# ScalarE waits for offsets ahead of its first pass over them, and the weight rows are loaded from ScalarE's queue

## The chip, the cores and the metric

The kernel runs on 1 core of a Trainium2 chip. The metric is the device time of the whole program in microseconds, as a median over runs. The engines are TensorE (PE), VectorE (DVE), ScalarE (ACT), GpSimd (POOL) and SyncE (SP), each with its own queue of instructions in program order; DMAs are issued from the queues of SP and ACT and run on 16 DMA engines.

## The reference, cut to what matters

The input x is (8, 32, 112, 112) in float32. Two residual blocks follow one another; the second one is a deformable convolution and fills most of the time.

```
x = x + _L0_conv_ref(_gn(x), ...)      # 3x3 conv, 1x1 conv, batch norm, clip at 0 and 255
x = x + _L1_conv_ref(_gn(x), ...)      # deformable conv:
    offset = conv2d(x, w_off, b_off)   # 18 offsets (dy, dx for 9 taps) per pixel
    for k in range(9):
        py = base_y + ki + off[:, k, 0];  px = base_x + kj + off[:, k, 1]
        samples.append(bilinear_sample(x_t, py, px))    # four neighbours, weights (1-wy)(1-wx), ...
    out = einsum('kbhwc,ock->bohw', sampled, weight) + bias
```

## The kernel before

The first stages normalise, convolve and write the normalised images (g1) and the offsets (l_scratch in the profile, `l_dram` in the code) to DRAM. The main stage then works through 29 **units** (DU = 29), each of two **halves** (HALVES = 2), so 58 steps t = 2 * unit + h and one to prepare ahead. For offsets below one pixel, bilinear sampling is a product of hats: `reach` (ScalarE) makes relu(-o), |o| and relu(o) from a buffer `o_back` of offsets, GpSimd (`complement`, `weigh`) multiplies y hats by x hats to 9 weights per tap for four images b (IB = 4), and SP stores those weights to DRAM (`store_weights`, `w_scratch` in the profile, two DMAs an image) and loads them again in another layout as `rows` (`load_rows`, four DMAs a step).

One step of TensorE is: three batches of sampling matmuls (`sample`, L1378), ten transposes of the next windows (`turn`, L1351), and then three times (JOBS = 3) a placing of rows by matmul (`place_hats`, L1366) followed by a third of the deformable convolution (`convolve_samples`, L1388). ScalarE and VectorE share the copies out of PSUM. On ScalarE these are `copy_samples` (L832), `copy_turned` (L842, L843) and `copy_hats` (L837); with each copy of hats goes one `reach` (L815) for the unit three ahead. TensorE can't place job j + 1 before the hats of job j are copied, nor the first third of a convolution before the turned windows are copied.

Nothing plans the order: each engine's queue is written out by hand, and semaphores tie them together. On SP one unit is `serve(unit, ...)`. In the loop it waits until the weights of unit + 1 are stored (L530), waits for the placed hats of step 2 * unit + 1 (L534) and loads the rows of the next step (L523), loads x1 (L539) and the strip of unit + 2 (L496), stores the weights of unit + 2 for two images (L513), waits for the next placed hats (L534) and loads rows again, stores the weights of the other two images, waits for the sums (`summed`), stores the unit's output (L557), and last loads the offsets of unit + 4 into `o_back` (`load_offsets`, L503). ScalarE's `work_ahead(unit, ...)` begins with `wait_reach`, a wait for the offsets of unit + 3 (L820) and for weights of GpSimd, and goes on with the copies of the two halves. The last three units have no `reach`, and no wait for offsets.

Names of the trace: `images` is the buffer that holds rows, weight, hats and sampled in the main stage, `early` the turned windows, `kernels` the loaded x1, `mixing` and `reached` the two sets of hats.

Of the kernel before, what the change touches and what calls it, by code (L numbers as in the profile page):

```python
# [34 lines left out]
B, C, H, W = 8, 32, 112, 112  # L35
# [14 lines left out]
NJ = 3  # L50
JJ = NJ * NJ
# [3 lines left out]
LY, LX = 2, 6  # L55
# [4 lines left out]
HALVES = -(-(W + LY) // (LX * NW))  # L60
# [8 lines left out]
DU = -(-G * NR // QUADS)  # L69
# [6 lines left out]
JOBS = NP  # L76
# [63 lines left out]
def build(nc, x, wbin, w1x1, params, woff, wdef, ident, spread, place,  # L140
          inside, diag, select, pixel, firsts, from_end, out):
    with ExitStack() as ctx:
# [48 lines left out]
        reach = sb("reach", [UP, UNITS, BX])  # L191
# [234 lines left out]
        def _(sp):  # L426
# [71 lines left out]
            def load_offsets(unit, a):  # L498
                src = l_dram[0:1, bass.ds(unit * RU * OROW, RU * OROW)]
                for q in range(2):  # L500
                    for ly in range(LY):
                        own, first = (q * LY + ly) * NPAIR * TAPS, (q * NPAIR * LY + ly) * TAPS
                        sp.dma_start(o_back[own:own + NPAIR * TAPS, a, 0:OBLK], bass.AP(  # L503
                            tensor=src.tensor, offset=src.offset + first * OBLK,
                            ap=[[LY * OROW, NPAIR], [OBLK, TAPS], [1, OBLK]])).then_inc(offsets_in[a], 16)
# [8 lines left out]
                                     weight[:, b, :, :, h * PART:(h + 1) * PART].rearrange(  # L514
                                         "p y x n -> p (y x) n")).then_inc(weight_stored[b], 16)

            by_line = w_dram.rearrange("t b j (q l n) -> t b (j q) l n", q=2, l=LY)

            def load_rows(t):
                for e in range(2):  # L520
                    for ly in range(LY):
                        first = (e * LY + ly) * C
                        sp.dma_start(rows[first:first + JJ * 2, :, :, :].rearrange("p b q n -> p b (q n)"),  # L523
                                     by_line[bass.ds(t, 1), 2 * e:2 * e + 2, :, ly, :].rearrange(
                                         "o b m n -> (o m) b n")).then_inc(rows_landed, 16)

            def weights_stored(unit):
                for stored in weight_stored:
                    sp.wait_ge(stored, 16 * HALVES * (unit + 1))
                    sp.sem_inc(waits_over, 1)  # L530

            def next_rows(t):
                sp.wait_ge(place_done, JOBS * (t + 1))
                sp.sem_inc(waits_over, 1)  # L534
                load_rows(t + 1)

            def load_x1(unit, a):
                for h in range(2):
                    sp.dma_start(x1_back[h * 2 * C:(h + 1) * 2 * C, a, :].rearrange("p (q n) -> p q n", q=IP),  # L539
# [17 lines left out]
                    sp.dma_start(dst, src[:, :, skip * LY * W:(skip + n) * LY * W]).then_inc(out_stored[a], 16)  # L557

            def serve(unit, a, more, g=None):
                if more >= 1:  # L560
                    weights_stored(unit + 1)
                    next_rows(HALVES * unit + 1)
                    load_x1(unit + 1, 1 - a)
                if more >= 2:
                    sp.wait_ge(window_ready, 2 * HALVES * (unit + 1))
                    sp.sem_inc(waits_over, 1)
                    load_strip(unit + 2, a)
                    store_weights(unit + 2, range(IP))
                if more >= 1:
                    next_rows(HALVES * unit + 2)  # L570
                else:
                    sp.wait_ge(place_done, JOBS * HALVES * DU)
                    sp.sem_inc(rows_landed, 64)
                if more >= 2:
                    store_weights(unit + 2, range(IP, IB))
                sp.wait_ge(summed, HALVES * (unit + 1) + 1)
                sp.sem_inc(waits_over, 1)
                store_out(unit, a, g)
                if more >= 4:
                    sp.wait_ge(reach_ready, HALVES * NJ * (unit + 3))  # L580
                    sp.sem_inc(waits_over, 1)
                    load_offsets(unit + 4, a)

            sp.wait_ge(x1_ready, BUFS + G * NCH)
            sp.wait_ge(g1_stored[0], 16)
# [5 lines left out]
            for n in range(NCH):  # L591
                store_offsets(NCH + n, n % 2)
                if n == SOON:
                    store_weights(0, range(IB))
                    weights_stored(0)
                    load_rows(0)
                    load_offsets(2, 0)
            sp.wait_ge(g1_stored[1], 16)
            for a in range(2):
# [3 lines left out]
            sp.wait_ge(reach_ready, HALVES * NJ * 2)  # L603
            load_offsets(3, 1)
            sp.wait_ge(conv_taken, BUFS + 2 * G * NCH)
            next_rows(0)

            middle_unit = NR // QUADS
            for unit in range(2):
# [144 lines left out]
        def _(act):  # L754
# [31 lines left out]
            def relu(t, a):  # L786

                act.wait_ge(x1_ready, t + 1)
                nc.scalar.activation(
                    y_in[:, a, :].rearrange("p (r w) -> p r w", w=W),  # L790
                    y_rows(images, t // NCH, NCH - 1 - t % NCH), ACT.Relu,
                    bias=bn_affine[:, 1:2], scale=bn_affine[:, 0:1]).then_inc(relu_done, 1)
# [14 lines left out]
            with act.Fori(0, NCH // 2 + 1) as j:  # L807
                for a in range(2):
                    relu(2 * j + a, a)
            def reach(unit, a, reached, h, j):  # L810
                kind, scale = ((ACT.Relu, -1.0), (ACT.Abs, 1.0), (ACT.Relu, 1.0))[j]
                src = some(o_back[:, a, :], h * HALF_W, (OPITCH, 2 * IB), (1, LX), (LX, NW))
                dst = some(reached.rearrange("p j a n -> p (j a n)"), j * 2 * IB * BOTH + h * PART,
                           (BOTH, 2 * IB), (NW, LX), (1, NW))
                nc.scalar.activation(dst, src, kind, scale=scale).then_inc(reach_ready, 1)  # L815
# [7 lines left out]
            def reach_of(unit, a, reached, weighed):  # L823
                wait_reach(unit, a, weighed)
                for h in range(HALVES):
                    for j in range(NJ):
                        reach(unit, a, reached, h, j)
# [38 lines left out]
            for n in range(NCH):  # L866
                if n == NCH - EARLY + 1:
                    store_normalised(G - 1)
                copy_offsets((G - 1) * NCH + n, n % 2)
                if n == 0:  # L870
                    reach_of(0, 0, reaches[1], 0)
                elif n == SOON - 1:
                    reach_of(1, 1, reaches[1], 1)

            def lay(t, more=lambda j: None):
                copy_turned(t)
                for j in range(JOBS):
                    copy_hats(t, j)
                    more(j)

            def work(unit, a, more=lambda h, j: None):
                for h in range(HALVES):
                    for i in range(NS):
                        copy_samples(HALVES * unit + h, i)
                    lay(HALVES * unit + h + 1, lambda j: more(h, j))

            def work_ahead(unit, a):
                wait_reach(unit + 3, 1 - a, unit + 2)
                work(unit, a, lambda h, j: reach(unit + 3, 1 - a, reaches[1 - a], h, j))

            act.wait_ge(g1_stored[1], 16)
            lay(0)
            act.wait_ge(conv_done, BUFS + 2 * G * NCH)
            reach_of(2, 0, reaches[0], 0)
            in_pairs(act, 0, DU - 3, work_ahead)
            for unit in range(DU - 3, DU):
                work(unit, unit % 2)

            wins = count(act, "act_windows")

# [654 lines left out]
```

## Time and profile before

| | us |
|---|---|
| median of 3 runs | 1944.44 |
| their range | 1931.9 to 1947.69 |
| the profiled execution, as timed | 1940.74 |
| its span in the profile | 1938.9 |
| main stage, first placing to the last (about 663 to 1853) | 1190 |

The span is what the profile covers, from the first instruction to the last; the profiled execution's own time is 1.84 us longer. The mean clock granted to TensorE over the span was 0.835 of full speed.

### The profile page before, as it was taken

How to read it: one execution, taken by the hardware profiler on the slowest of the kernel's cores; microseconds unless marked ns; L12 is line 12 of the kernel's file. 1: busy time of each engine (PE TensorE's matmuls, PEld its weight loads, DVE VectorE, ACT ScalarE, POOL GpSimd, SP SyncE). 2: the span in 40 equal slices, each digit the busy share in tenths (PEclk: the TensorE clock that was granted, in tenths of full speed). 3: DMA queues.
4: the chain of work that ended last, by engine and by line, in shares of the span. 5: the costliest groups of instructions: out<-in, count | busy, mean ns of one | idle time of the engine just before them, and what ended most of it. 6: DMA issues, size and time to landing. Idle time of an engine off the chain costs nothing.

```text
span 1938.9 us, 71586 instructions
## 1 busy us (share of the span) xinstructions
PE 1335.5 (69%) x30612; PEld 818.6 (42%) x30613; DVE 922.7 (48%) x1215; ACT 580.6 (30%) x755; POOL 681.8 (35%) x510
## 2 busy tenths in 40 slices
PE   1999992499699756666655666666555666666952
PEld 1554551133233344454444444455444444444731
DVE  5566545766344334444433334444333344444772
ACT  1000002221101234444333334444333344434422
POOL 3554540464286123333222223333222233333300
PEclk9999996799799777887777777788777777878985
DMA  9600004555525644455554444455454444545610
GB/s 255 237 0 0 0 0 143 178 165 163 204 56 151 162 101 89 96 119 98 103 99 100 91 90 88 93 119 109 99 103 92 90 88 90 116 99 106 133 30 7
DMA packets 227595, 201.73 MB, mean 104 GB/s; under 512 B 182804, under 2 KB 202350, under 8 KB 227314
## 3 DMA queue, kind: packets, MB, share of 16 engines
q1 hardware_dynamic: 226450, 186.93, 42.2%
q10 hardware_dynamic: 528, 13.70, 1.7%
q0 software_dynamic: 592, 0.83, 0.2%
q8 instruction: 8, 0.13, 0.0%
q14 instruction: 17, 0.14, 0.0%
HBM read 101.90 MB, written 99.52 MB: 104 GB/s over the span
## 4 chain that ended last, share of the span: by engine, by line
PE 49%; DMA 21%; SPq 18%; issue 5%; DVE 4%; ACT 2%; ACTq 1%; DVEq 0%; POOL 0%; POOLq 0%
PE ps L1326 24%; PE ps L1388 9%; PE ps L1366 9%; DMA images<-w_scratch 8%; DMA o_back<-l_scratch 8%; SPq L513 8%; SPq L523 3%; PE ps L1378 3%; PE ps L1351 3%; SPq L503 3%; SPq L557 2%; DMA early<-in_x 1%; DMA l_scratch<-mixing 1%; ACT images L832 1%; DMA images<-in_x 1%
## 5 line engine op out<-in xcount | busy, mean ns | idle before, releaser
L1326 PE MATMUL ps<-mixing,kernels 128*128 128x448 f32 (+1 forms) x1344 | 520.8, 551 | 118.6 <-POOL mixing L680 113.2
L1378 PE MATMUL ps<-images,early 32*32 32x108 f32 x18560 | 284.3, 278 | 398.6 <-ACT images L832 380.6
L1378 PEld LDWEIGHTS ps<-images,early 32*32 32x32 f32 x18560 | 235.5, 107 | 453.5 <-issue 441.9
L1326 PEld LDWEIGHTS ps<-mixing,kernels 128*128 128x128 f32 (+1 forms) x1344 | 227.7, 170 | 410.5 <-issue 282.9
L1155 DVE COPY images<-ps 128x648 f32<-128x648 f32 x174 | 158.0, 908 | 487.1 <-PE ps L1378 482.6
L680 POOL TENSOR_TENSOR mixing<-images 128x560 f32 (+1 forms) x224 | 274.0, 1255 | 302.4 <-PE ps L1326 131.6
L703 POOL COPY windows<-strips 128x640 f32<-128x640 f32 x116 | 81.7, 736 | 819.3 <-PE ps L1351 812.4
L832 ACT COPY images<-ps 128x648 f32<-128x648 f32 x174 | 131.1, 769 | 559.1 <-DMA o_back<-l_scratch 439.9
L1388 PE MATMUL ps<-images,w 64*64 64x224 f32 x4176 | 257.2, 379 | 0.0
L1160 DVE COPY images<-ps 128x720 f32<-128x720 f32 x177 | 160.7, 908 | 133.9 <-PE ps L1366 133.2
L1388 PEld LDWEIGHTS ps<-images,w 64*64 64x64 f32 x4176 | 149.6, 140 | 83.8 <-issue 51.7
L1366 PE MATMUL ps<-images,place_sb 18*64 18x180 f32 x5664 | 174.3, 359 | 12.8 <-DMA images<-w_scratch 10.4
L782 ACT ACTIVATE early<-ps,chan 128x448 f32<-128x448 f32 (+1 forms) x56 | 35.4, 632 | 474.8 <-PE ps L1326 456.6
L983 DVE TENSOR_TENSOR early<-early,ps 128x448 f32<-128x448 f32 (+1 forms) x112 | 64.4, 615 | 233.0 <-PE ps L1326 233.0
L837 ACT COPY images<-ps 128x720 f32<-128x720 f32 x177 | 144.2, 815 | 101.4 <-PE ps L1366 100.9
L721 POOL TENSOR_TENSOR images<-reached 72x1080 f32<-72x1080 f32 x60 | 148.7, 2496 | 13.6 <-DMA w_scratch<-images 10.2
L721 POOL TENSOR_TENSOR images<-mixing 72x1080 f32<-72x1080 f32 x56 | 138.7, 2496 | 3.7 <-POOL mixing L710 3.7
L1366 PEld LDWEIGHTS ps<-images,place_sb 18*64 18x64 f32 x5664 | 107.8, 146 | 73.7 <-issue 71.9
L947 DVE BATCH_NORM_STATS2 stats<-images (+1 forms) x168 | 95.7, 618 | 30.4 <-DMA images<-in_x 17.3
L1351 PE MATMUL ps<-ident_sb,windows 128*128 128x128 f32 x590 | 101.7, 335 | 2.7 <-DVE mixing L989 2.5
L815 ACT ACTIVATE reached<-o_back 72x480 f32<-72x480 f32 x90 | 97.4, 1093 | 2.2 <-DMA o_back<-l_scratch 2.2
L1351 PEld LDWEIGHTS ps<-ident_sb,windows 128*128 128x128 f32 x590 | 85.5, 175 | 18.1 <-issue 18.1
(103 smaller groups left out, 748.9 us busy)
## 6 DMA issues: line engine op xcount, KB each, us to landing
w_scratch<-images SPq DMA_DIRECT2D x232, 151.9 KB
images<-w_scratch SPq DMA_DIRECT2D x232, 151.9 KB
strips<-g_scratch SPq DMA_DIRECT2D x29, 581.0 KB, 7.2
kernels<-x_scratch SPq DMA_DIRECT2D x58, 232.0 KB, 6.5
x_scratch<-images SPq DMA_DIRECT2D x28, 464.0 KB, 2.8
images<-in_x SPq DMA_DIRECT2D x8, 1568.0 KB, 15.1
early<-in_x SPq DMA_DIRECT2D x28, 448.0 KB, 3.7
out<-mixing SPq DMA_DIRECT2D x55, 224.0 KB, 3.9
```

The source lines that it names most:

```text
L513: sp.dma_start(own[h, b, :, :].rearrange("j (p n) -> p j n", n=PART), weight[:, b, :, :, h * PART:(h + 1) * PART].rearrange("p y x n -> p ...
L680: nc.gpsimd.tensor_tensor(mixed[:, a, i, :].rearrange("p (r x) -> p r x", r=LINES), lines(images, g, n, one), lines(images, g, n, other), ...
L721: nc.gpsimd.tensor_tensor(weight[:, b, :, :, :], some(flat, (IB + b) * BOTH, (0, NJ), (step, NJ), (1, BOTH)), some(flat, b * BOTH, (step, ...
L832: nc.scalar.copy(dst, src).then_inc(samp_act, 1)
L837: nc.scalar.copy(dst, src).then_inc(hats_act, 1)
L1155: nc.vector.tensor_copy(dst, src).then_inc(samp_dve, 1)
L1160: nc.vector.tensor_copy(dst, src).then_inc(hats_dve, 1)
L1326: mm = pe.matmul(conv_ps[a][0:m, i, :], kernel, mixed[:, a, i, ky * W // 2:ky * W // 2 + HALFC], start=(ky == 0), stop=(ky == 2))
L1351: mm = pe.transpose(ps[:, 4 + w // 4, w % 4 * P:(w % 4 + 1) * P], windows[:, w, :, :].rearrange("p g q -> p (g q)"), ident_sb[:])
L1366: mm = pe.matmul(dst, place_sb[r, lx, :], moving, start=True, stop=True)
L1378: mm = pe.matmul(dst, turned[q, w, c], hats[q, at:at + SLOTS], start=True, stop=True)
L1388: mm = pe.matmul(ps[c, 6 + q, 0:acc_n], w3[r, k, :], some(sampled[r, :], k * LINE + (half * HALF + ky) * PART + kx, (PART, HALF), (1, HALF ...
```

## The change

On ScalarE `wait_reach` moves from the start of `work_ahead` to the place right ahead of the first `reach` of the unit, behind the three copies of samples, the two of turned windows and the first of hats. `load_rows` moves from SP to ScalarE: it stands behind the last copy of hats of a half and ahead of that half's last `reach`. With it goes the wait for stored weights, which on ScalarE stands once per unit, behind the copies of samples of the first half. On SP the loading of offsets moves from the end of `serve` to the place between the two stores of weights, so it no longer stands behind the wait for `summed`; and `serve` begins with one wait, for the placed hats of its unit's second step. The first two loads of rows get places of their own on ScalarE, one among the last convolutions and one behind `lay(0)`.

```diff
@@ SP
-            def weights_stored(unit):
-                for stored in weight_stored:
-                    sp.wait_ge(stored, 16 * HALVES * (unit + 1))
-                    sp.sem_inc(waits_over, 1)
-
-            def next_rows(t):
-                sp.wait_ge(place_done, JOBS * (t + 1))
-                sp.sem_inc(waits_over, 1)
-                load_rows(t + 1)
...
             def serve(unit, a, more, g=None):
+                sp.wait_ge(place_done, JOBS * HALVES * (unit + 1))
+                sp.sem_inc(waits_over, 1)
                 if more >= 1:
-                    weights_stored(unit + 1)
-                    next_rows(HALVES * unit + 1)
                     load_x1(unit + 1, 1 - a)
                 if more >= 2:
                     sp.wait_ge(window_ready, 2 * HALVES * (unit + 1))
                     sp.sem_inc(waits_over, 1)
                     load_strip(unit + 2, a)
                     store_weights(unit + 2, range(IP))
-                if more >= 1:
-                    next_rows(HALVES * unit + 2)
-                else:
-                    sp.wait_ge(place_done, JOBS * HALVES * DU)
+                if more < 1:
                     sp.sem_inc(rows_landed, 64)
+                if more >= 4:
+                    sp.wait_ge(reach_ready, HALVES * NJ * (unit + 3))
+                    sp.sem_inc(waits_over, 1)
+                    load_offsets(unit + 4, a)
                 if more >= 2:
                     store_weights(unit + 2, range(IP, IB))
                 sp.wait_ge(summed, HALVES * (unit + 1) + 1)
                 sp.sem_inc(waits_over, 1)
                 store_out(unit, a, g)
-                if more >= 4:
-                    sp.wait_ge(reach_ready, HALVES * NJ * (unit + 3))
-                    sp.sem_inc(waits_over, 1)
-                    load_offsets(unit + 4, a)
@@ ACT, among the last convolutions
+                elif n == SOON + 2:
+                    for stored in weight_stored:
+                        act.wait_ge(stored, 16 * HALVES)
+                    act.sem_inc(waits_over, 1)
+                    load_rows(0)
@@ ACT, main stage (load_rows is as it was on SP, with act.dma_start)
-            def work(unit, a, more=lambda h, j: None):
+            def weights_stored(unit):
+                for stored in weight_stored:
+                    act.wait_ge(stored, 16 * HALVES * (unit + 1))
+                act.sem_inc(waits_over, 1)
+
+            def work(unit, a, more=lambda h, j: None, rows_too=True):
                 for h in range(HALVES):
                     for i in range(NS):
                         copy_samples(HALVES * unit + h, i)
-                    lay(HALVES * unit + h + 1, lambda j: more(h, j))
+                    if h == 0 and rows_too:
+                        weights_stored(unit + 1)
+
+                    def between(j):
+                        if j == JOBS - 1 and rows_too:
+                            load_rows(HALVES * unit + h + 2)
+                        more(h, j)
+
+                    lay(HALVES * unit + h + 1, between)
 
             def work_ahead(unit, a):
-                wait_reach(unit + 3, 1 - a, unit + 2)
-                work(unit, a, lambda h, j: reach(unit + 3, 1 - a, reaches[1 - a], h, j))
+                def ahead(h, j):
+                    if h == 0 and j == 0:
+                        wait_reach(unit + 3, 1 - a, unit + 2)
+                    reach(unit + 3, 1 - a, reaches[1 - a], h, j)
+
+                work(unit, a, ahead)
 
             act.wait_ge(g1_stored[1], 16)
             lay(0)
+            weights_stored(0)
+            load_rows(1)
```

ScalarE's queue, in the loop over pairs of units, from the start of a unit to its first pass over offsets. Before:

```order
L820 ISA [waits offsets_in1]
L830 ISA [waits weight_ready]
L832 COPY images<-ps 128x2x9x2x18 [waits samp_done]
L830 REGISTER_ALU
L832 COPY images<-ps 128x2x9x2x24 [waits samp_done]
L830 REGISTER_ALU
L832 COPY images<-ps 128x2x9x2x18 [waits samp_done]
L840 REGISTER_ALU
L842 COPY early<-ps 128x256 [waits turn_done]
L843 COPY early<-ps 128x512
L835 ISA
L837 COPY images<-ps 128x2x180x2 [waits place_done]
```

The same stretch after (the lines of the new file are 16 lower):

```order
L816 COPY images<-ps 128x2x9x2x18 [waits samp_done]
L814 REGISTER_ALU
L816 COPY images<-ps 128x2x9x2x24 [waits samp_done]
L814 REGISTER_ALU
L816 COPY images<-ps 128x2x9x2x18 [waits samp_done]
L872 ISA
L824 REGISTER_ALU [waits weight_stored3,weight_stored2,weight_stored0,weight_stored1]
L826 COPY early<-ps 128x256 [waits turn_done]
L827 COPY early<-ps 128x512
L819 ISA
L821 COPY images<-ps 128x2x180x2 [waits place_done]
L802 ISA
```

The wait for offsets (L820 before, L804 after, one row below the last one here) moved from the head of the unit to behind the first copy of hats; between the copies of samples and those of turned windows there is now a wait for the stored weights of all four images.

SP's queue in `serve`, the loop's end, from the second store of weights to the unit's last load. Before:

```order
L513 DMA w_scratch<-images 72x9x60
L510 REGISTER_ALU
L513 ISA [waits weight_ready]
L513 DMA w_scratch<-images 72x9x60
L513 ISA
L513 DMA w_scratch<-images 72x9x60
L576 ISA
L557 ISA [waits summed]
L557 DMA out<-mixing 64x2x448
L557 ISA
L557 DMA out<-mixing 64x2x448
L580 ISA
```

Behind that stand `L503 ISA [waits reach_ready]` and the four loads of `o_back`. After, from the last store of the first two images to the first store of the other two:

```order
L513 DMA w_scratch<-images 72x9x60
L552 ISA
L503 ISA [waits reach_ready]
L503 DMA o_back<-l_scratch 18x1x927
L503 ISA
L503 DMA o_back<-l_scratch 18x1x927
L503 ISA
L503 DMA o_back<-l_scratch 18x1x927
L503 ISA
L503 DMA o_back<-l_scratch 18x1x927
L510 REGISTER_ALU
L513 ISA [waits weight_ready]
```

The loads of offsets moved from behind the unit's output to between the two stores of weights; the loads of rows that stood there are gone from SP.

## Rows read from the trace of the kernel before

**Rows 1.** The profile's part 4: chain that ended last, by engine.
```profile
PE 49%; DMA 21%; SPq 18%; issue 5%; DVE 4%; ACT 2%; ACTq 1%; DVEq 0%; POOL 0%; POOLq 0%
```

**Rows 2.** Waits of the span: who waited for whom, us, times, longest.
```profile
ACT images L832 <- DMA o_back<-l_scratch: 439.9, 26, 18.2
PE ps L1378 <- ACT images L832: 380.6, 26, 15.8
```

**Rows 3.** Chain in order of time, one unit: start us, us, what.
```profile
1102.96 3.16 SPq L513
...
1107.49 0.64 SPq L557
...
1111.11 5.45 DMA o_back<-l_scratch
...
1116.83 0.71 ACT images L832
...
1117.68 1.96 PE ps L1378 x92
```

**Rows 4.** The same chain view at both ends of the counted stretch.
```profile
694.07 0.90 PE ps L1366 x32
...
1775.58 0.88 PE ps L1366 x32
...
1784.81 1.30 PE ps L1388 x24
...
1788.21 0.88 PE ps L1366 x32
...
1827.13 0.88 PE ps L1366 x32
```

**Rows 5.** SP's timeline, a unit without a wait for offsets: start, us, line.
```profile
1776.55 1.39 SPq L523 DMA_DIRECT2D images<-w_scratch  x4
1777.98 1.34 SPq L539 DMA_DIRECT2D kernels<-x_scratch  x2
...
1780.09 7.73 SPq L513 DMA_DIRECT2D w_scratch<-images  x4
1789.17 1.38 SPq L523 DMA_DIRECT2D images<-w_scratch  x4
1790.67 6.60 SPq L513 DMA_DIRECT2D w_scratch<-images  x4
1797.38 1.89 SPq L557 DMA_DIRECT2D out<-mixing  x2
```

**Rows 6.** SP's own waits from 1797 to 1803 us.
```profile
SPq L530 <- DMA w_scratch<-images: 2.5, 1, 2.5
```

**Rows 7.** ScalarE's timeline around a unit's first copy of hats.
```profile
1122.00 0.37 ACT L842 COPY early<-ps 128x256 f32<-128x256 f32 x1 [1.62 <-PE ps L1351]
1122.27 0.59 ACT L843 COPY early<-ps 128x512 f32<-128x512 f32 x1
1123.10 0.82 ACT L837 COPY images<-ps 128x720 f32<-128x720 f32 x1 [0.24 <-PE ps L1366]
```

**Rows 8.** Stretches of 1 us: PE, PEld, DVE, ACT, POOL, PEclk, DMA share, GB/s.
```profile
1155.00:1156.00 1.00, 0.00 (x0) 0.00 (x0) 0.00 (x0) 0.00 (x0) 0.00 (x0) 0.50 0.13 52
```

**Rows 9.** Timelines of ScalarE's and SP's DMA issues, 618 to 641 us.
```profile
619.92 0.35 ACTq L852 DMA_DIRECT2D g_scratch<-images  x1
...
630.76 9.77 SPq L459 DMA_DIRECT2D o_scratch<-mixing  x1
```

**Rows 10.** ScalarE's timeline at the main stage's start.
```profile
670.71 5.93 ACT L815 ACTIVATE mixing<-o_back 72x480 f32<-72x480 f32 x6
684.82 1.49 ACT L832 COPY images<-ps 128x648 f32<-128x648 f32 x2 [8.19 <-DMA o_back<-l_scratch]
```

More of the change, by code:

```diff
@@ L515, in store_weights @@
                                          "p y x n -> p (y x) n")).then_inc(weight_stored[b], 16)
[L517 to L525, printed above, removed]
-            def weights_stored(unit):
-                for stored in weight_stored:
-                    sp.wait_ge(stored, 16 * HALVES * (unit + 1))
-                    sp.sem_inc(waits_over, 1)
-            def next_rows(t):
-                sp.wait_ge(place_done, JOBS * (t + 1))
-                sp.sem_inc(waits_over, 1)
-                load_rows(t + 1)
             def load_x1(unit, a):
@@ L594, in _ @@
                     store_weights(0, range(IB))
-                    weights_stored(0)
-                    load_rows(0)
                     load_offsets(2, 0)
@@ L605, in _ @@
             sp.wait_ge(conv_taken, BUFS + 2 * G * NCH)
-            next_rows(0)
             middle_unit = NR // QUADS
@@ L809, in _, with load_rows @@
                     relu(2 * j + a, a)
+            by_line = w_dram.rearrange("t b j (q l n) -> t b (j q) l n", q=2, l=LY)
+            def load_rows(t):
+                for e in range(2):
+                    for ly in range(LY):
+                        first = (e * LY + ly) * C
+                        act.dma_start(rows[first:first + JJ * 2, :, :, :].rearrange("p b q n -> p b (q n)"),
+                                     by_line[bass.ds(t, 1), 2 * e:2 * e + 2, :, ly, :].rearrange(
+                                         "o b m n -> (o m) b n")).then_inc(rows_landed, 16)
             def reach(unit, a, reached, h, j):
@@ L896, in _ @@
             for unit in range(DU - 3, DU):
-                work(unit, unit % 2)
+                work(unit, unit % 2, rows_too=unit < DU - 1)
             wins = count(act, "act_windows")
```

## The prediction

> **What bounds the kernel now.** I read the chain that ended last first: TensorE holds 49% of it, but DMA and SP's queue hold 39% together, so something beside arithmetic is being waited for [rows 1]. The table of waits names it: ScalarE's copy of samples waited 26 times, 439.9 us in all, for `o_back`, and TensorE's sampling matmuls waited 26 times, 380.6 us, for that copy [rows 2]. The chain in order of time shows one such turn: SP stores weights, stores the output, loads offsets, 5.45 us later they land, ScalarE copies, TensorE goes on [rows 3]. The offsets are asked for last in SP's unit, behind sums that end the unit, and needed first in ScalarE's next one, so the whole tail of SP's work stands between two units of TensorE.
>
> To count it I take P, the end of the placing of a unit's second step. P of unit 0 is at 694.97 (694.07 + 0.90), P of unit 25 at 1776.46, P of unit 27 at 1828.01 [rows 4]. So a unit with the wait takes (1776.46 - 694.97) / 25 = 43.26 us, one without it (1828.01 - 1776.46) / 2 = 25.78 us. From unit 0 to unit 27 there are 27 intervals, 1133.04 us. The change can only act on these and on the start; the rest of the span stays.
>
> **The change, part by part.**
>
> The wait for offsets. It moves about 8 us down ScalarE's unit, and the load moves up in SP's from the last place to the middle. In SP's order it now starts behind two stores of weights, about 11 us behind P (below), and lands some 5.5 us after its last issue [rows 3], near P + 20; even with 5 us of contention it is there by the first pass over offsets, which comes in the next unit's first `lay`, at P + 22 at the earliest and near P + 29 by what follows. I cost this wait at nothing; its cover is that first step of the next unit. Of 17.5 us per unit this frees all, if nothing else ends late.
>
> What is late next. ScalarE now waits, behind the copies of samples of each unit's first half, until all weights of the next unit are stored. Queued behind it are the copies of turned windows and of hats; TensorE waits for both. The stores for that wait are the second half of SP's previous unit, so they end late in any case. When? The unit without a wait for offsets shows it: P at 1776.46; SP issues rows, x1, strip, four stores (7.73 us), rows, four stores (6.60 us, done at 1797.27), the output until 1799.27, and then still waits 2.5 us for the stores [rows 5, 6]. So they had landed at 1801.8, that is P + 25.3. ScalarE reaches its wait earlier: the next step's placing ends at 1789.09 = P + 12.6 [rows 4], the rows now start one copy of hats later (0.82, [rows 7]), and the last copy of samples ends some 6.6 us after a placing: P + 20. So a wait of 5 us or more is left, and it sets the end.
>
> From the landing S to the next P: two copies of turned windows, 0.37 and 0.59, about 0.3 for the semaphores, then convolution, placing, convolution, placing, in the trace 1784.81 to 1789.09 = 4.28 [rows 4, 7]. Together 5.55. A unit then takes (S - P) + 5.55.
>
> How S - P changes. Taken off SP: two loads of rows, 1.39 + 1.38 us of issue, and the wait between them. Put in: four loads of offsets ahead of the last four stores. The bytes are the same as before, so what SP saves in issue need not be saved in transfers: the first four stores took 7.73 us to issue where a quiet one of SP's issues takes a third of a microsecond (1.39 for four, [rows 5]), which says that they waited for transfers ahead of them. So the gain is between 0 and 1.4 us (one load's issue), and I take 0. The offsets cost between 0 and 5.0 us: alone on the DMA engines they run at a share of 0.13, that is 2 of 16 engines, for about 5 us [rows 8]. If the later stores need these two engines, they wait the whole 5 us; if not, nothing. I take 2, since SP's turn at this place was not free of waiting before and some of the 5 us falls into it. So S - P = 25.4 + 2 = 27.4 and a unit takes **32.95 us**; the bounds are 24.0 + 5.55 = 29.55 and 30.4 + 5.55 = 35.95.
>
> The Trainium skill bears on this ("DMA: Bandwidth & Descriptors", Why a DMA increments its semaphore by 16 and not by 1, on how many engines): a DMA from SP or ScalarE uses the lowest-numbered engines, as many as divide its slowest dimension, so two for these loads, and every store uses those two as well. The share of 0.13 agrees; by that rule the unit is the longer one, 35.95.
>
> The loads of rows on ScalarE. Eight DMAs a unit, four for 1.39 us [rows 5], so 2.8 us of ScalarE's queue per unit. One set is issued 0.8 us later than before, and TensorE's next placing waits for it: two such delays make TensorE's own round 25.78 + 1.6 = 27.4 us, below 32.95, so they are hidden behind the wait for weights; without that cover they would cost 1.6 us a unit. The issue also holds ScalarE's last `reach` and the next copy of samples by 1.4 us; TensorE has two batches of sampling in hand there, so I cost it at nothing. Bounds of the hold: 0.35 us for one DMA as issued by ScalarE, and 9.77 us, which one SP issue took while a 6.6 MB store of ScalarE's was under way [rows 9].
>
> The Trainium skill (same page, Issuing engines are not separate DMA queues) says that a second issuing engine saves only issue time, since all DMAs run on the same engines. By it the move of the rows is worth none of the transfers' time; the sum has taken that gain as 0 too.
>
> The start. Before, ScalarE waited 8.19 us for offsets ahead of unit 0 [rows 10]; after, it issues rows (1.4) and copies: 6.8 us gained. The early load of rows stands ahead of the store of normalised images, and delays it by up to 1.4. Net 5.4 us. The last two intervals of the 27 get longer, 25.78 to 32.95; they are in the count.
>
> **The sum**, against the profiled execution's own 1940.74 us, 3.7 us below the median: 27 x 32.95 = 889.7, a gain of 1133.0 - 889.7 = 243.4, and 5.4 at the start: 1940.74 - 248.8 = **1692 us**.
>
> **Rivals.**
>
> The offsets hold the stores in full: 35.95 us a unit, 970.7, so 1773 us. For it: the share of 0.13 for 5 us, and that they are issued just ahead of the last stores. Against: it needs just these engines to be late for every store.
>
> No wait for weights is left: TensorE's round of 27.4 us sets the pace, 739.8, so 1542 us. It needs S - P below 20, and against it stands the 25.3 that the trace shows with nothing in SP's way but rows. For it: SP no longer waits for a placing between its stores.
>
> The hold of ScalarE's DMA issues. SP's stores are long to issue, and ScalarE's rows come while they are going. If each set of four rows waits out 6.6 us of stores [rows 5], TensorE's round is 27.4 + 2 x 6.6 = 40.6 us, 1096, so 1898 us. The single 9.77 us speaks for such a hold, the size of that other store (6.6 MB against 0.6) against it.
>
> **Slower** than before: the same hold from another size on. Each set of rows is on TensorE's path, so a unit is 27.4 + 2 H, with H the hold of a set; it decides at H = 7.9 us, where 43.26 is reached. At 9.77 a unit is 46.9, 1267, so 2070 us.
>
> No change: the offsets are late still, because their load waits behind stores that the transfers hold; 1936 to 1941 us. The 9 us between P + 20 and P + 29 above speak against it.
>
> **How the numbers follow.** Forecast 0.55 (1600 to 1735 us, from 29.55 to 34.5 a unit), offsets in full 0.20 (1773), no wait left 0.10 (1542), hold 0.08 (1898), no change 0.02, slower 0.05. From 1595 to 1785 us the first two are in with a little of the others on each side: 0.8. Three runs of before lie within 0.8%, so 1% is about what a measurement can tell. Faster 0.93, same 0.02, slower 0.05.
>
> **What would show it.** In the changed profile ScalarE's waits for `o_back` should be near nothing, and in their place some 27 waits of ScalarE, at the copy of turned windows, for `w_scratch`, 5 to 10 us each; TensorE waits as often for the turned windows or hats. P to P should be 30 to 36 us. SP should sit idle several microseconds in each unit at its new first wait. Four rows from ScalarE's queue should take about 1.4 us. I am wrong if `o_back` still heads the table, if TensorE waits longest for `rows`, or if ScalarE's issues take several microseconds a set.

## The result, and the profile after

The changed kernel takes 1807.45 us (median of 4 runs, 1797.89 to 1814.39), the kernel before on the same chip 1940.72: a ratio of 0.931 (95% interval 0.925 to 0.937). The profiled execution took 1814.39 us, with a span of 1812.5. The direction is that of the forecast, and so is one of the two new waits; the time lies above its range of 1595 to 1785 us. In the experiments below the kernel before takes 1900 to 1908 us on the chips that they ran on. So their times are compared by the ratio to it; microseconds per unit are those of each run's own trace, and differences of 2% between them count for nothing.

The table of waits of the changed kernel (who waited for whom, us in all, times, longest). It answers to [rows 2]:

```profile
PE ps L1374 <- DMA images<-w_scratch: 157.7, 54, 4.6
...
ACT early L826 <- DMA w_scratch<-images: 126.1, 24, 7.4
...
PE ps L1396 <- ACT early L826: 51.4, 22, 3.8
```

The 439.9 us that ScalarE waited for `o_back` are gone (4.6 us of such waits are left). In their place ScalarE waits 24 times at the copy of turned windows for stored weights, 5.3 us each, as forecast, and TensorE waits for it. But the longest wait of TensorE is another one: 54 times for rows, 157.7 us in all, where the kernel before had 10.4.

The ends of the placings that close units 0, 25 and 27, in TensorE's timeline (start, us). They answer to [rows 4]:

```profile
683.36 1.50 PE L1374 MATMUL ps<-images,place_sb 18*64 18x180 f32 x32
...
1631.14 0.86 PE L1374 MATMUL ps<-images,place_sb 18*64 18x180 f32 x32
...
1694.65 0.87 PE L1374 MATMUL ps<-images,place_sb 18*64 18x180 f32 x32
```

P of unit 0 is at 684.86, of unit 25 at 1632.00, of unit 27 at 1695.52. A unit with loads of offsets takes (1632.00 - 684.86) / 25 = 37.89 us, one without them 31.76. The 126.4 us between the two profiled executions are: 10.1 gained ahead of unit 0, 122.4 in the 27 intervals (1133.04 to 1010.66), and 6.1 lost behind them (span less P of unit 27: 117.0 against 110.9), where the last unit still has rows that land late.

One unit of SP, from P at 1103.23 to the next P at 1142.08. It answers to [rows 5]:

```profile
1103.46 1.52 SPq L519 DMA_DIRECT2D kernels<-x_scratch  x2
1105.24 0.39 SPq L496 DMA_DIRECT2D strips<-g_scratch  x1
1105.98 9.81 SPq L513 DMA_DIRECT2D w_scratch<-images  x4
1116.15 3.23 SPq L503 DMA_DIRECT2D o_back<-l_scratch  x4
1119.71 6.24 SPq L513 DMA_DIRECT2D w_scratch<-images  x4
```

And the end of that unit in the chain in order of time:

```profile
1122.90 10.56 DMA w_scratch<-images
...
1133.74 0.38 ACT early L826
...
1134.25 2.52 PE ps L1396 x24
1136.77 1.43 PE ps L1374 x32
1138.20 2.45 PE ps L1396 x24
1140.65 1.52 PE ps L1374 x32
```

The weights land at 1122.90 + 10.56 = 1133.46, that is P + 30.2, where P + 27.4 was forecast. From there to the next P it is 8.6 us, where 5.55 was: the same convolution of 24 matmuls takes 2.52 and 2.45 us instead of 1.30 [rows 4]. The clock of TensorE stands in the stretches of 1 us around it (PE, PEld, DVE, ACT, POOL, granted clock, DMA share, GB/s):

```profile
1131.00:1132.00 1.00, 0.77 (x32) 0.44 (x31) 0.14 (x1) 0.00 (x0) 0.73 (x2) 1.00 0.83 171
1132.00:1133.00 1.00, 0.00 (x0) 0.00 (x0) 1.00 (x2) 0.00 (x0) 1.00 (x1) 0.82 1.01 251
1133.00:1134.00 1.00, 0.00 (x0) 0.00 (x0) 0.95 (x1) 0.26 (x1) 1.00 (x2) 0.50 0.25 66
...
1141.00:1142.00 1.00, 1.00 (x32) 0.48 (x16) 0.00 (x0) 0.00 (x0) 0.00 (x0) 0.50 0.00 0
```

TensorE stands still from 1131.8 to 1134.2, the granted clock falls from 1.0 to 0.5 (1.2 GHz) meanwhile, and stays there until the placing is done. Over units 0 to 24 the trace gives, in the mean, 30.5 us from P to ScalarE's first copy behind the wait, which starts some 0.3 us behind the landing, and 7.3 from that copy to the next P. In 3 of the 25 units the convolution behind the wait took 1.4 us, and there the second part was 4.8; in the other 22 it was 6.3 us or more.

### The profile page after: what moved, and what is told of

The parts are those of the page before. It is cut to its first block, busy times and chain, and to the rows that moved or that the text cites. A ratio compares the mean times of both kernels' runs of the same rounds, so it can differ in the third digit from the quotient of the medians.

```text
span 1812.5 us, 71590 instructions
## 1 busy us (share of the span) xinstructions
PE 1397.6 (77%) x30612; PEld 844.1 (47%) x30613; DVE 926.8 (51%) x1215; ACT 579.1 (32%) x755; POOL 678.2 (37%) x510
## 4 chain that ended last, share of the span: by engine, by line
PE 44%; SPq 24%; DMA 20%; issue 5%; DVE 4%; ACT 1%; ACTq 1%; POOL 1%; DVEq 0%; POOLq 0%
PE ps L1334 27%; SPq L513 16%; DMA w_scratch<-images 12%; PE ps L1396 8%; PE ps L1374 6%; DMA images<-w_scratch 5%; SPq L503 4%; SPq L519 2%; DMA early<-in_x 1%; DMA images<-in_x 1%; DMA g_scratch<-images 1%; SPq L433 1%; PE ps L1386 1%; ACTq L790 1%; SPq L496 1%
## 5 line engine op out<-in xcount | busy, mean ns | idle before, releaser
L1396 PE MATMUL ps<-images,w 64*64 64x224 f32 x4176 | 333.0, 466 | 51.4 <-ACT early L826 51.4
L1374 PE MATMUL ps<-images,place_sb 18*64 18x180 f32 x5664 | 203.6, 408 | 160.0 <-DMA images<-w_scratch 157.7
L1386 PE MATMUL ps<-images,early 32*32 32x108 f32 x18560 | 262.6, 269 | 15.8 <-DVE mixing L1197 5.6
L1396 PEld LDWEIGHTS ps<-images,w 64*64 64x64 f32 x4176 | 185.0, 173 | 167.7 <-issue 114.9
L1386 PEld LDWEIGHTS ps<-images,early 32*32 32x32 f32 x18560 | 229.6, 105 | 61.0 <-issue 52.5
L1374 PEld LDWEIGHTS ps<-images,place_sb 18*64 18x64 f32 x5664 | 125.4, 167 | 237.8 <-issue 234.4
L756 ACT ACTIVATE early<-ps,chan 128x448 f32<-128x448 f32 (+1 forms) x56 | 35.3, 631 | 465.6 <-PE ps L1334 465.6
L799 ACT ACTIVATE mixing<-o_back 72x480 f32<-72x480 f32 x84 | 90.5, 1084 | 29.8 <-issue 28.5
L1359 PE MATMUL ps<-ident_sb,windows 128*128 128x128 f32 x590 | 77.0, 278 | 3.9 <-DVE mixing L997 2.5
## 6 DMA issues: line engine op xcount, KB each, us to landing
strips<-g_scratch SPq DMA_DIRECT2D x29, 581.0 KB, 10.1
```

The source lines that it names most:

```text
L1374: mm = pe.matmul(dst, place_sb[r, lx, :], moving, start=True, stop=True)
L1386: mm = pe.matmul(dst, turned[q, w, c], hats[q, at:at + SLOTS], start=True, stop=True)
L1396: mm = pe.matmul(ps[c, 6 + q, 0:acc_n], w3[r, k, :], some(sampled[r, :], k * LINE + (half * HALF + ky) * PART + kx, (PART, HALF), (1, HALF ...
```

## The experiments

The theory after this: three things make a unit long, the loads of offsets that hold the stores, the low clock, and rows that land late from ScalarE's queue. The main rival is that the new order on SP is too long in any case, wherever the rows are issued. The first four kernels:

**Offsets behind both stores.**

```diff
-                if more >= 4: (wait for reach_ready) load_offsets(unit + 4, a)
                 if more >= 2:
                     store_weights(unit + 2, range(IP, IB))
+                if more >= 4: (wait for reach_ready) load_offsets(unit + 4, a)
```

> Edit: the changed kernel, with SP's loads of offsets moved from between the two stores of weights to behind the second. In the changed kernel a unit with these loads takes 37.9 us (P to P), a unit without them 31.7, and the weights for ScalarE's wait land at P + 30.5 against P + 26. Theory: the loads, which sit for 5 us at a DMA share of 0.13, hold the stores issued behind them; with the stores ahead, they land near P + 26 and a unit takes 32.5 to 34.5 us, 1665 to 1720 us in all. Rival: the stores are late because ScalarE's row loads now share the DMA engines with them; then the landing stays near P + 30 and the time within 1790 to 1815 us.

Measured: 1842.89 us, ratio 0.972 (0.965 to 0.979), slower than the changed kernel. Both expectations missed. The wait for stored weights is gone altogether, as the theory says, but a unit still takes 38.6 us. Its table of waits:

```profile
PE ps L1374 <- DMA images<-w_scratch: 167.7, 54, 5.0
```

So there is a second limit close under the first: TensorE's own round with late rows. The loads of offsets are now issued beside the second set of rows, which land 10.9 us behind the step's end in the mean, against 9.5 in the changed kernel; that the loads hold them is likely, but not shown by itself.

**Loads of offsets over more rows.** Each load is cut in two, one for each pair (ScalarE's wait counts eight loads instead of four; the lines that work out `own` and the address are left out):

```diff
-                        sp.dma_start(o_back[own:own + NPAIR * TAPS, a, 0:OBLK], bass.AP(...
-                            ap=[[LY * OROW, NPAIR], [OBLK, TAPS], [1, OBLK]])).then_inc(offsets_in[a], 16)
+                        for pair in range(NPAIR):
+                            sp.dma_start(o_back[own:own + TAPS, a, 0:OBLK], bass.AP(...
+                                ap=[[OBLK, TAPS], [1, OBLK]])).then_inc(offsets_in[a], 16)
```

> Edit: the changed kernel, with each load of offsets cut into two, one for each of its two pairs, so that a load's slowest dimension is 9 rows and not 2; eight loads instead of four, the same bytes, at the same place. Theory (the loads hold few DMA engines for long): spread over more engines they are over sooner, the stores land 3 to 4 us earlier, a unit takes 34 to 35 us, 1700 to 1735 us in all, although SP issues more. Rival (the loads cost SP's issue time, 3.2 us, and nothing else): eight issues cost 3 us more, and the time is 1800 to 1890 us.

Measured: 1702.72 us, ratio 0.895 (0.891 to 0.900); a unit takes 33.6 us. SP's timeline of one unit and the waits that are left:

```profile
1046.46 9.77 SPq L515 DMA_DIRECT2D w_scratch<-images  x4
1056.58 4.03 SPq L505 DMA_DIRECT2D o_back<-l_scratch  x8
1061.08 2.38 SPq L515 DMA_DIRECT2D w_scratch<-images  x4
```

```profile
PE ps L1376 <- DMA images<-w_scratch: 126.1, 42, 5.3
...
ACT early L828 <- DMA w_scratch<-images: 20.4, 10, 2.8
```

SP issues 0.8 us more for the loads, and the stores behind them are issued in 2.38 us instead of 6.24. The theory holds and the rival falls: for the most part the loads hold the stores through the few DMA engines that they use, not through SP's issue time. The landings say how much. By the counts on the stores' semaphores, in the mean of units 1 to 24, the last store of a unit lands at P + 30.4 in the changed kernel, at P + 25.2 with the loads cut, and at P + 22.2 in the run before, with no loads ahead of it. So the loads cost the stores about 8 us, of which the cut takes away 5; the other 3 are no more than SP needs to issue the loads, 4.03 us here. The rule of the Trainium skill quoted in the prediction (the slowest dimension sets the number of engines) agrees with this: with the same bytes at the same place, that dimension went from 2 to 9, and the number of loads from four to eight.

**Rows on SP.** The kernel before, with the wait moved and the offsets loaded between the stores:

```diff
 def work_ahead(unit, a):
-    wait_reach(unit + 3, 1 - a, unit + 2)
+    (inside the copies, at h == 0 and j == 0) wait_reach(unit + 3, 1 - a, unit + 2)
...
 def serve(unit, a, more, g=None):
     (rows, x1, strip, stores, rows as before)
+    if more >= 4: (wait for reach_ready) load_offsets(unit + 4, a)
     if more >= 2: store_weights(unit + 2, range(IP, IB))
     (wait for summed) store_out(unit, a, g)
-    if more >= 4: (wait for reach_ready) load_offsets(unit + 4, a)
```

> Edit: the kernel before with two parts of the change alone: the wait for offsets ahead of the first pass over them, and the loads of offsets between SP's two stores of weights. The rows stay on SP, with the waits for stored weights. Theory (the new bound comes with the rows' move to ScalarE, whose wait for stored weights holds the copies behind it, and whose loads land late beside the stores): without that part TensorE's round and SP's wait for the stores overlap and a unit takes 29 to 32 us, 1590 to 1670 us in all, faster than the whole change. Rival (SP's one queue of rows, stores and offsets is itself too long): 37 us a unit or more, 1790 us or more.

Measured: 1597.08 us, ratio 0.840 (0.837 to 0.844); 29.5 us a unit. Two parts of the change without the third gain 16%, the whole 7%: moving the rows costs 9% of the time of before. The main rival falls here. The last store lands no earlier than in the changed kernel (P + 30.9 against P + 30.4); but here SP meets the wait for it, ahead of the rows alone, and waits 51.1 us in all, and no copy that TensorE needs stands behind it.

**The wait at its loads.**

```diff
-                    if h == 0 and rows_too:
-                        weights_stored(unit + 1)
...
                         if j == JOBS - 1 and rows_too:
+                            if h == 0:
+                                weights_stored(unit + 1)
                             load_rows(HALVES * unit + h + 2)
```

> Edit: the changed kernel with ScalarE's wait for stored weights moved from behind the copies of samples to right ahead of the row loads that need it, behind the last copy of hats of the first half. Theory (the wait costs because copies that need no weights are queued behind it): TensorE's placing no longer waits for it; a unit is TensorE's round with late rows, 32 to 35 us, 1670 to 1740 us. Rival (the rows are what is late in any case, so the wait only changes its place): 1780 to 1815 us.

Measured: 1747.82 us, ratio 0.9185 (0.915 to 0.922); 35.3 us a unit. Faster than the change by a little: ScalarE now asks for the rows at P + 0.5, so the wait is off the path although the stores land as late (P + 30.0). The round with late rows is left, and 1747.82 is 8 us above the range that I gave.

The second four. **Work added on TensorE:**

```diff
+                    for again_ in range(FILL if j == 0 and fill else 0):   # FILL = 3
+                        place_hats(j, False)
                     place_hats(j)
...
-            with pe.Fori(0, HALVES * DU) as t:
-                step(t)
+            with pe.Fori(0, DU) as unit:
+                for h in range(HALVES):
+                    step(HALVES * unit + h, h == 0)
```

> Edit: the changed kernel with work added and nothing taken away: on TensorE the first placing of a unit's second step, which ends ahead of ScalarE's wait for stored weights, is done four times over (three extra sets of 32 matmuls of the same values into the same place). In the changed kernel TensorE idles there, the granted clock is at half in the rows that follow (the third of a convolution takes 2.52 us instead of 1.37), and from the landing of the weights to the end of the placing it is 7.4 us in the mean instead of some 5. Theory (the idle time costs a second time through the clock): with the idle time filled those rows run at full clock, a unit takes 35.5 to 36.5 us instead of 37.9, ratio to the kernel before 0.89 to 0.915. Rival (the copies and the landing set the pace, the clock is hidden): no faster, ratio 0.925 or above, since 2.6 us of matmuls were added per unit.

Measured: 2107.15 us, ratio 1.101 (1.093 to 1.108). Neither expectation, since the edit brought another cost: with a loop body of two steps TensorE stands still in the middle of its matmuls, 412.0 us in all, released by nothing that the trace shows. The chain in time, 1119 to 1131 us, and the row of the DMA queue that loads instructions, 8 packets in the changed kernel:

```profile
1119.15 1.78 PE ps L1389 x93
1120.94 7.05 issue
1127.99 1.85 PE ps L1389 x79
```

```profile
q8 instruction: 314, 5.14, 1.1%
```

That the loading of instructions is what TensorE waits for is likely from this row, but not tested by itself. The run says nothing on the clock.

**The wait for offsets alone**, without the other parts (the diff of `work_ahead` above on the kernel before):

> Edit: the kernel before with one part of the change alone, the wait for offsets ahead of the first pass over them; the offsets are still loaded last in SP's unit, the rows on SP. Theory: the offsets land as late as before, about P + 32 us without the stall, and the wait is now met about 8 us later in the unit, so a unit takes 35 to 36.5 us instead of 43.3, ratio 0.88 to 0.91. Rival (the wait just moves and TensorE loses the same): ratio 0.98 or above.

Measured: 1736.99 us, ratio 0.911 (0.909 to 0.913); 35.2 us a unit. The unit is in the theory's range and the ratio at the edge of it; and this one part alone beats the whole change.

**The rows alone** (the changed kernel, with `wait_reach` at the head of the unit and `load_offsets` at SP's end, as they were):

> Edit: the changed kernel with the other two parts undone: the wait for offsets is again at the head of ScalarE's unit, the offsets are loaded last in SP's; the rows and the wait for stored weights stay on ScalarE. Theory (the rows' move is a loss by itself: rows land 3 us later per step, and the clock falls oftener): slower than the kernel before by 2 to 6 us a unit, ratio 1.03 to 1.08. Rival (the rows' move frees SP of 2.8 us of issue in a chain that SP ends): faster, ratio 0.93 to 0.97.

Measured: 1950.12 us, ratio 1.019 (1.010 to 1.028). Slower by some 2%, less than expected. The old wait hides much of the late rows: TensorE waits 110.6 us for rows instead of 10.4, but ScalarE waits 274.8 us for `o_back` instead of 439.9. The last three units have no such wait and take 34.5, 31.0 and 29.7 us where the kernel before took 25.7, 25.9 and 24.5. That is 19 us, about half of the loss; where the rest stands is not shown, as the only trace of the kernel before is of an execution of 1940.74 us, and on this run's chip that kernel takes 1908.

**Stores that wait for rows.**

```diff
                     load_strip(unit + 2, a)
+                    sp.wait_ge(rows_landed, 64 * (HALVES * unit + 3))
+                    sp.sem_inc(waits_over, 1)
                     store_weights(unit + 2, range(IP))
```

> Edit: the changed kernel, with SP waiting ahead of its first four stores of weights until the rows that ScalarE has just asked for are landed. Theory (from ScalarE's queue the rows land late, 11.5 us after P against 8, because the stores that SP issues meanwhile share the DMA engines with them): the rows land near P + 8, so the first step ends near P + 14 instead of P + 18; the stores and with them the next unit's wait come 2 to 4 us later, ratio 0.93 to 1.0. Rival (the rows are late because ScalarE asks late or its queue is slow): the rows land as late as in the changed kernel, P + 11.

Measured: 1828.79 us, ratio 0.960 (0.957 to 0.963). In its timeline the next placing still starts at 1114.35, P + 11.2 (P = 1102.27 + 0.87), though no store was issued until then:

```profile
1102.27 0.87 PE L1376 MATMUL ps<-images,place_sb 18*64 18x180 f32 x32
...
1103.38 1.80 ACTq L792 DMA_DIRECT2D images<-w_scratch  x4
...
1105.14 0.39 SPq L496 DMA_DIRECT2D strips<-g_scratch  x1
...
1114.35 1.51 PE L1376 MATMUL ps<-images,place_sb 18*64 18x180 f32 x32 [4.04 <-DMA images<-w_scratch]
...
1114.59 2.47 SPq L513 DMA_DIRECT2D w_scratch<-images  x4
```

My theory of the moment falls: it isn't the stores that make the first rows late. What is left beside them is the loads of x1 and of the strip.

The last four. **Rows alone on the DMA engines:** the same wait, ahead of `load_x1` instead.

```diff
                 if more >= 1:
+                    sp.wait_ge(rows_landed, 64 * (HALVES * unit + 3))
+                    sp.sem_inc(waits_over, 1)
                     load_x1(unit + 1, 1 - a)
```

> Edit: the changed kernel, with SP waiting at the head of its unit until the rows that ScalarE has just asked for are landed; in the run where SP waited only ahead of its stores, the rows still landed at P + 11. Theory (from ScalarE's own queue the rows share the DMA engines with the loads of x1 and the strip, that stood behind them when all were in SP's queue): alone, the rows land at P + 6.5 to P + 8, and TensorE's first step ends near P + 14 instead of P + 18. The rest starts later, so the time hardly changes, ratio 0.92 to 0.97. Rival (loads from ScalarE's queue are slow by themselves): rows at P + 10 or later.

Measured: 1831.81 us, ratio 0.961 (0.955 to 0.967). Now the placing follows 7.2 us behind P (1103.92 + 0.86), and TensorE's step is over at P + 12.6 in the mean of the units, as in the kernel before:

```profile
1103.92 0.86 PE L1376 MATMUL ps<-images,place_sb 18*64 18x180 f32 x32
...
1105.03 1.67 ACTq L792 DMA_DIRECT2D images<-w_scratch  x4
...
1111.95 0.87 PE L1376 MATMUL ps<-images,place_sb 18*64 18x180 f32 x32
...
1111.97 1.55 SPq L519 DMA_DIRECT2D kernels<-x_scratch  x2
```

So loads from ScalarE's queue are not slow by themselves. They are late because x1 and the strip, which stood behind the rows in SP's queue, now run beside them. The Trainium skill states the mechanism ("DMA: Bandwidth & Descriptors", Queues, rings and completion order): a DMA engine takes turns between the queues that have work for it. The 11.2 us beside other loads and 7.2 alone agree with that. The other side of it shows too: SP's loads and stores start later, ScalarE's wait for stored weights grows from 126.1 to 292.2 us, and the kernel is slower than the changed one (0.961 against 0.931).

**Transposes three times:**

```diff
+                for _ in range(0 if first else 2):
+                    turn(False)
                 turn()
```

> Edit: the changed kernel with work added: the ten transposes of a step are done three times over into the same place, 2.6 us more of TensorE's work in a stretch in which it waits for rows anyway. The run that repeated a placing said nothing on the clock, as its loop was twice as long and TensorE stood still for 7 us at a time with instructions being loaded; here the loop grows by 40 instructions. Theory (idle time costs a second time through the clock): the thirds of a convolution behind the wait for weights run at 1.4 us more often than at 2.5, from the landing to the next P it is 5 to 6 us instead of 7.4, and the ratio is 0.89 to 0.925. Rival: the rows are no faster or nothing hangs on them, ratio 0.93 to 0.98.

Measured: 1796.32 us, ratio 0.942 (0.935 to 0.949): the rival's range. The mean from the landing to the next P fell from 7.3 to 6.7 us and the unit from 37.9 to 37.4, too little to count. TensorE's first step, behind the late rows, did end earlier, at P + 17.0 instead of P + 18.6, but the wait for weights covers that. That the clock is low there, and what the low rows cost, is read from the changed kernel's trace; that busy work ahead of the wait would give it back, this run doesn't show.

**Two repairs at once** (the wait at its loads, and the cut loads of offsets):

> Edit: the changed kernel with two repairs at once: the wait for stored weights right ahead of the row loads, and the loads of offsets cut into two of nine rows. Alone they gave ratios of 0.9185 and 0.895. Theory (with the wait for weights off the path, TensorE's round with rows that land late from ScalarE's queue is what is left, 16 us a step): 32 to 33.5 us a unit, ratio 0.875 to 0.895, still well above the 0.840 with the rows on SP. Rival (the two holds were all that the rows' move cost): 29 to 30 us, ratio 0.83 to 0.85.

Measured: 1716.67 us, ratio 0.901 (0.895 to 0.907); 34.1 us a unit, no better than the cut loads alone (0.895). More than expected, and far from the rival's 0.83 to 0.85: with both holds gone, the rows from ScalarE's queue still cost what separates this from the kernels with rows on SP. ScalarE asks for the first rows at P + 0.5, so the wait for weights is off the path; but TensorE stands still until they land, and what follows runs at half clock (a placing and a convolution, then a stretch of 1 us):

```profile
1069.77 1.51 PE L1375 MATMUL ps<-images,place_sb 18*64 18x180 f32 x32 [4.72 <-DMA images<-w_scratch]
1071.20 2.52 PE L1397 MATMUL ps<-images,w 64*64 64x224 f32 x24
```

```profile
1074.00:1075.00 1.00, 1.00 (x32) 0.54 (x16) 0.00 (x0) 0.00 (x0) 0.00 (x0) 0.50 0.40 122
```

In the mean the first step ends at P + 20.7 here and at P + 12.6 where the rows ran alone. Of these 8.1 us, 4.1 are the later start of its first placing (P + 11.6 against P + 7.5), and 4.0 are the rows behind it, which take 9.1 us instead of 5.1. So rows that land late cost about twice their delay here, the second half through the clock.

**The best version:** rows on SP, the wait moved, the loads of offsets between the stores and cut in two.

> Edit: rows on SP (as in the kernel before), the wait for offsets ahead of the first pass over them, the loads of offsets between the two stores of weights, and each of these loads cut into two of nine rows. With uncut loads a unit took 29.5 us at a ratio of 0.840, and ScalarE still waited 62 us in all for offsets. Theory: the cut loads are over some 3 us sooner and hold the last four stores less, so ScalarE's wait for offsets goes and a unit takes 26.5 to 28.5 us, ratio 0.79 to 0.82. Rival (TensorE's round is all that is left): ratio 0.835 to 0.845.

Measured: 1534.66 us, ratio 0.8065 (0.803 to 0.811), 27.4 us a unit. The waits of TensorE and ScalarE for rows and offsets that are left:

```profile
PE ps L1372 <- DMA images<-w_scratch: 61.6, 53, 2.7
...
ACT reached L817 <- DMA o_back<-l_scratch: 3.5, 10, 0.6
...
ACT mixing L817 <- DMA o_back<-l_scratch: 1.8, 5, 0.6
```

## Why the prediction was wrong

**What bounds the kernel, and where the stall goes** held: the wait for `o_back` went, a wait of ScalarE for stored weights took its place, 24 times, and TensorE waited for it. But one of the signs that I had named for being wrong came as well: TensorE waits longest for rows.

**"I take 2" for the offsets, and "I take 0" for the gain** were mis-sized. The landing came at P + 30.3 in the mean, where 27.4 was forecast and 30.4 was the upper bound (the sum takes 25.4 for the kernel before, where its reading gives 25.3). With the loads of offsets behind the stores it came at P + 22.2, so they cost about 8 us ahead of them, not 2 and not at most 5: SP's issue of the four loads, 3.23 us, wasn't in the sum, and the hold came in full, some 5 us that the cut took away. That part of it would fall into other waiting was an argument with no row behind it. Taking the rows off SP, on the other hand, brought the landing forward by about 3 us (P + 25.3 before, P + 22.4 with the rows' move alone), where I took 0 and at most 1.4. The rival that took the hold in full had the right landing, but by luck: both of its parts were too small, and the errors cancel.

**"Together 5.55"** was mis-sized: from the landing to the next P it is 7.6 in the mean, since the rows behind the wait run at half clock in 22 of 25 units. I took rows from a stretch without a wait and set them behind a wait. The kernel before had TensorE at low clock right behind its stall: the sampling there took 1.96 us [rows 3], and the same batch takes 1.38 in its trace where no stall stands ahead of it. The sum left that out.

These two make up 2.9 + 2.0 = 4.9 us a unit, the whole of 37.89 against 32.95, and times 25 some 123 us. The last two intervals, at 31.76, take back 2.4, the start gained 10.1 instead of 5.4, and the last units lost 6.1 that I hadn't counted. Together that is the 122 us between the forecast's 1692 and the profiled 1814.

**"TensorE's own round 25.78 + 1.6 = 27.4 us ... hidden"** failed as a mechanism, though it hardly shows in the time. I priced the move of rows at a later issue only, and that delay did not come: the rows are asked for at P + 0.25 in the mean, before at P + 0.30, as ScalarE issues them while its copy of hats is still running:

```profile
1103.33 0.82 ACT L821 COPY images<-ps 128x720 f32<-128x720 f32 x1 [0.31 <-PE ps L1374]
...
1103.47 1.80 ACTq L790 DMA_DIRECT2D images<-w_scratch  x4
```

What came is that they land late. TensorE's first placing starts at P + 11.2 in the mean instead of P + 7.5, and its first step ends at P + 18.6 instead of P + 12.6; the 2.3 us beyond the late start are low clock again (in the unit shown above, 0.50 from 1116 to 1119 us). With the wait for weights off the path, that round alone is 34 to 39 us. It was covered by the wait for weights, as I said, but the cover was about as long as what it hid. I had quoted the rule of the Trainium skill that DMAs of two issuing engines interleave, and drawn from it that nothing is gained; that the rows lose their place ahead of the other loads follows from it as well.

**The hold of ScalarE's DMA issues** did not come: four rows took 1.4 to 2.0 us throughout.

## What to carry to other kernels

A queue is also an order of rank: while the rows stood ahead of x1 and the strip in one DMA queue, they had the engines first. A load on the critical path that moves to a second queue gives up that rank and shares the engines with whatever the first queue issues meanwhile, so it should move only if it can bear that; otherwise the other loads should move. Price a small DMA by the engines it holds and by its issue, not by its bytes; and price what stands behind a wait with rows that stand behind a wait.

## What the runs showed of the hardware that was not expected

A loop body of TensorE twice as long, with 96 matmuls added, made the queue that loads instructions carry 5.14 MB in 314 packets instead of 0.13 MB in 8, and TensorE stood still for 7 us at a time; the kernel took 18% longer than without the edit (1.101 to 0.931).

The four stores of weights behind the loads of offsets took 6.24 us to issue with the loads on two rows and 2.38 with the loads on nine: in the mean of the units it was 7.3 and 2.7. So how long SP is busy with an issue depends on what was issued ahead of it, and not only on the DMA that it issues.
